# Order of the steps of a routed tile, and how the experts' numbers reach the engines

**Trace summary.** The page is one execution under the profiler, slowest core; times in us unless marked ns, Lnnn a source line. Parts: engine busy times, 40 slices in busy tenths (PEclk is TensorE's granted clock), DMA queues, the critical chain, the costliest instruction groups (busy, mean ns, idle before and its releaser), DMA issues.

```text
span 284.4 us, 8797 instructions
## 1 busy us (share of the span) xinstructions
PE 257.9 (91%) x2323; PEld 215.5 (76%) x2323; DVE 196.7 (69%) x765; ACT 165.1 (58%) x458; POOL 166.5 (59%) x209
## 2 busy tenths in 40 slices
PE   7698969999999999999988579889999999999991
PEld 7573758899899999958434348738898999999880
DVE  3897796889666666516988889847887666666335
ACT  1768475556465665654799786256464656556430
POOL 8667777777454455432635478777777454544600
PEclk9957999999999999999999999999999999999997
DMA  7799933354531101127001102251446511011165
GB/s 228 200 362 357 182 100 93 93 146 117 151 84 40 40 30 39 39 75 251 3 0 37 58 30 87 81 140 61 124 134 153 141 40 40 30 40 37 40 229 225
DMA packets 30582, 31.00 MB, mean 109 GB/s; under 512 B 5060, under 2 KB 23912, under 8 KB 30536
## 3 DMA queue, kind: packets, MB, share of 16 engines
q1 hardware_dynamic: 24928, 20.89, 26.0%
q0 software_dynamic: 4544, 9.38, 10.1%
q10 hardware_dynamic: 1064, 0.16, 0.3%
HBM read 15.90 MB, written 12.42 MB: 100 GB/s over the span
## 4 chain that ended last, share of the span: by engine, by line
PE 59%; POOL 13%; DVE 11%; DMA 7%; issue 5%; ACT 3%; SPq 1%; POOLq 0%; DVEq 0%; ACTq 0%
PE ps L1254 27%; PE ps L1140 10%; PE ps L1142 8%; PE ps L1141 6%; POOL sorted L488 5%; DMA w1raw<-routed 4%; PE ps L1234 3%; DVE bn L743 2%; POOL rstd L459 2%; ACT rows L545 2%; POOL att_r L472 2%; DMA routed<-y,xg 2%; DVE w L808 2%; POOL routed L496 1%; POOL att_r L477 1%
## 5 line engine op out<-in xcount | busy, mean ns | idle before, releaser
L593 ACT ACTIVATE h<-ps,b1T 128x128 f32<-128x128 f32 x312 | 89.2, 368 | 68.3 <-PE ps L1142 65.3
L496 POOL DMA_INDIRECT routed<-y,xg x78 | 74.9, 961 | 57.4 <-DVE y L961 48.8
L1254 PE MATMUL ps<-w,h 128*128 x624 | 89.0, 287 | 0.0
L488 POOL DMA_INDIRECT sorted<-rows,slot x64 | 65.1, 1017 | 25.2 <-issue 19.0
L1254 PEld LDWEIGHTS ps<-w,h 128*128 128x128 f32 x624 | 75.3, 191 | 2.1
L1142 PE MATMUL ps<-xgT,w 128*128 128x128 f16 x312 | 63.8, 223 | 0.0
L1140 PE MATMUL ps<-xgT,w 128*128 128x128 f16 x312 | 62.8, 223 | 0.3
L1141 PE MATMUL ps<-xgT,w 128*128 128x128 f16 x312 | 62.0, 219 | 0.0
L951 DVE CAST xgT<-ps 128x128 f16<-128x128 f32 x78 | 22.5, 288 | 31.0 <-PE ps L1142 25.3
L961 DVE SCALAR_TENSOR_TENSOR y<-ps,xg,y 128x128 f32<-128x128 f32 x78 | 27.4, 351 | 10.8 <-PE ps L1254 6.3
L1140 PEld LDWEIGHTS ps<-xgT,w 128*128 x312 | 30.1, 97 | 6.2 <-issue 2.8
(11 more groups left out here) (163 smaller groups left out, 315.3 us busy)
## 6 DMA issues: line engine op xcount, KB each, us to landing
xg<-sorted SPq DMA_DIRECT2D x78, 65.0 KB
w1raw<-routed SPq DMA_DIRECT2D x8, 512.0 KB, 6.2
w1raw<-in_L_ffn_Wfc SPq DMA_DIRECT2D x1, 2048.0 KB, 12.2
rows<-rows SPq DMA_DIRECT2D x8, 256.0 KB, 5.2
routed<-y,xg POOLq DMA_INDIRECT x78, 2.7
sorted<-pads SPq DMA_DIRECT2D x16, 65.0 KB
xs<-in_L_attn_x SPq DMA_DIRECT2D x4, 256.0 KB, 3.5
sorted<-rows,slot POOLq DMA_INDIRECT x64, 4.4
```

The lines of the kernel that those rows point to most:

```text
L488: pool.indirect_dma_start(out=sorted_dram[layer][:, :], out_offset=bass.IndirectOffsetOnAxis(ap=slot[:, at + t:at + t + 1], axis=0), in_=r ...
L496: pool.indirect_dma_start(out=routed_dram[layer][:, :], out_offset=bass.IndirectOffsetOnAxis(ap=xgt_i[:, i, C:C + 1], axis=0), in_=y[:, i ...
L593: ins = act.activation(h[:, i % H_BUFS, at], bank(i % UP_BANKS)[:, at], ACT.Gelu_apprx_tanh, scale=un_reg, bias=b1T[:, ds(e * J + j, 1)])
L1254: ins = pe.matmul(to, h[:, i % H_BUFS, j * P:(j + 1) * P], w2f[:, ds(e * HID + j * C, C)], start=(j == 0), stop=(j == J - 1))
```

**Timings so far.**

| | us |
|---|---|
| median of three runs | 287.42 (285.98 to 288.4) |
| profiled execution: time, span | 286.23, 284.4 |
| TensorE busy (matmul), share | 257.9, 91% |
| VectorE busy, share | 196.7, 69% |
| ScalarE busy, share | 165.1, 58% |
| GpSimd busy, share | 166.5, 59% |
| down matmuls (L1254), busy | 89.0 |
| up matmuls (L1140, L1141, L1142), busy | 62.8, 62.0, 63.8 |
| turn transposes (L1234), busy | 21.7 |

**Reference program.**

```python
def moe(x):                     # 2048 tokens of 128, 8 experts, top 2
    shared = new_gelu(xf @ Wfc_s + bfc_s) @ Wproj_s + bproj_s
    probs = softmax(xf @ Wr)
    topk_p, topk_i = top_k(probs, 2)          # normalized to sum 1 -> gate
    for e in range(8):
        h = new_gelu(xf @ Wfc[e] + bfc[e]) @ Wproj[e] + bproj[e]
        routed = routed + h * gate[:, e:e + 1]
    return shared + routed
x = x + 0.5 * moe(layernorm(x))
x = x + attn(layernorm(x))      # gates, then h = (1 - z) * h + z * c along time
x = x + 0.5 * moe(layernorm(x))
```

**Modification.** TensorE's order in a step becomes turn i+2, down i-2, up i. The transposes have three PSUM banks and the halves three buffers (before: two), the first product's results two banks (before: three). VectorE evicts tile i-2 and then splits tile i+2 (before: evicts i-3, then splits). The experts' numbers are no longer packed: each is an int32 of its own, and every engine loads them into registers four at a time, still three tiles ahead, with one register for each tile.

```diff
+READ = 4
-UP_BANKS = 3
+UP_BANKS = 2
-TURN_BANKS = (6, 5)
+TURN_BANKS = (6, 5, 7)
-Y_BANKS = (7, 3, 4)
+Y_BANKS = (2, 3, 4)
...
         def read_experts(eng, regs, layer, i):
-            if i in FIRST[0:STAGES]:
-                s = FIRST.index(i)
-                at = slice(s * WORDS, s * WORDS + -(-SIZE[s] // PACK))
+            if i < G and (i - FIRST[stage(i)]) % READ == 0:
+                s = stage(i)
+                n, at = min(READ, FIRST[s + 1] - i), s * TABLE + i - FIRST[s]
                 eng.wait_ge(experts_known, STAGES * layer + s + 1)
-                eng.load(regs[at], tile_word[0:1, at])
+                eng.load(regs[i:i + n], tile_expert[0:1, at:at + n])
 
         def expert(eng, regs, i):
-            at, bit = word(i)
-            return eng.snap((eng.snap(regs[at], min_val=0, max_val=E ** PACK - 1) >> bit) & (E - 1))
+            return eng.snap(regs[i], min_val=0, max_val=E - 1)
...
             def split(layer, i):
                 dve.wait_ge(xg_turned, layer * G + i + 1)
-                if i >= 2:
-                    dve.wait_ge(up_ready, layer * G + i - 1)
...
-                for i in range(G + 3):
-                    if i >= 3:
-                        evict(layer, i - 3, expert(dve, regs, i - 3))
+                for i in range(G + 2):
+                    if i >= 2:
+                        evict(layer, i - 2, expert(dve, regs, i - 2))
...
             def turn(layer, i):
-                else:
-                    pe.wait_ge(xgT_ready, layer * G + i - 1)
...
             def up(layer, i, e):
-                if i + 2 >= G:
-                    pe.wait_ge(xgT_ready, layer * G + i + 1)
+                pe.wait_ge(xgT_ready, layer * G + i + 1)
...
                     if i + 2 < G:
                         turn(layer, i + 2)
+                    if i >= 2:
+                        down(layer, i - 2, e[i - 2])
                     if i < G:
                         e.append(expert(pe, regs, i))
                         up(layer, i, e[i])
-                    if i >= 2:
-                        down(layer, i - 2, e[i - 2])
                     read_experts(pe, regs, layer, i + READ_AHEAD)
```

More of the change, by code:

```diff
@@ L42 @@
 TABLE = 32
-PACK = 8
-WORDS = 4
+READ = 4
 READ_AHEAD = 3
@@ L69 @@
 LAYERS = 2
-assert C == P and E == 8 and SIZE_MAX <= min(TABLE, PACK * WORDS)
+assert C == P and E == 8 and SIZE_MAX <= TABLE and TABLE % READ == 0
 def macaron(nc, x_in, gamma, beta, wg, bg, wc, bc, wfc_s, bfc_s, wproj_s, bproj_s, wr, wfc, bfc, wproj, bproj, out):
@@ L192, in macaron @@
         rt = sb("rt", [P, 2, SIZE_MAX])
-        tile_expert = sb("tile_expert", [P, PACK * WORDS])
-        tile_word = sb("tile_word", [P, STAGES * WORDS], I32)
-        power8 = sb("power8", [P, PACK * WORDS])
+        tile_expert = sb("tile_expert", [P, STAGES * TABLE], I32)
         tile_row = sb("tile_row", [P, STAGES * TABLE], I32)
@@ L204, in macaron @@
         xgt_i = xg[:, 0:G * RW].bitcast(I32).rearrange("p (g w) -> p g w", w=RW)
-        xgT = sb("xgT", [P, 2, 2, P], F16)
+        xgT = sb("xgT", [P, 3, 2, P], F16)
         h = sb("h", [P, H_BUFS, HID])
@@ L297, in stage @@
             return next(s for s in range(STAGES) if i < FIRST[s + 1])
-        def word(i):
-            s = stage(i)
-            return s * WORDS + (i - FIRST[s]) // PACK, 3 * ((i - FIRST[s]) % PACK)
         def read_experts(eng, regs, layer, i):
-            if i in FIRST[0:STAGES]:
-                s = FIRST.index(i)
-                at = slice(s * WORDS, s * WORDS + -(-SIZE[s] // PACK))
+            if i < G and (i - FIRST[stage(i)]) % READ == 0:
+                s = stage(i)
+                n, at = min(READ, FIRST[s + 1] - i), s * TABLE + i - FIRST[s]
                 eng.wait_ge(experts_known, STAGES * layer + s + 1)
-                eng.load(regs[at], tile_word[0:1, at])
+                eng.load(regs[i:i + n], tile_expert[0:1, at:at + n])
         def expert(eng, regs, i):
-            at, bit = word(i)
-            return eng.snap((eng.snap(regs[at], min_val=0, max_val=E ** PACK - 1) >> bit) & (E - 1))
+            return eng.snap(regs[i], min_val=0, max_val=E - 1)
         def runs(layer, i):
@@ L449, in _ @@
             pool.iota(pads_i[:, :, C], [[P, PADS]], base=KN, channel_multiplier=1).then_inc(pads_made, 1)
-            pool.memset(tile_expert[:, :], 0.0)
-            for q in range(PACK):
-                pool.memset(power8[:, :].rearrange("p (w q) -> p w q", q=PACK)[:, :, q:q + 1], float(E ** q))
             def ln_rstd(layer, g):
@@ L527, in _ @@
         def _(act):
-            regs = [act.alloc_register(f"act_expert_{k}") for k in range(STAGES * WORDS)]
+            regs = [act.alloc_register(f"act_expert_{k}") for k in range(G)]
             un_reg = act.alloc_register("act_un")
@@ L738, in _ @@
             link = steps.link
-            regs = [dve.alloc_register(f"dve_expert_{k}") for k in range(STAGES * WORDS)]
+            regs = [dve.alloc_register(f"dve_expert_{k}") for k in range(G)]
             def add_stats(g):
@@ L916, in find_rows @@
                                              ALU.add).then_inc(rows_known, 1)
[L917 to L923, removed]
+                dve.tensor_scalar(tile_expert[:, at], rt[:, 0, 0:n], float(E - 1), None, ALU.min).then_inc(experts_known, 1)
             def take_tiles(s):
@@ L947, in split @@
                 dve.wait_ge(xg_turned, layer * G + i + 1)
-                if i >= 2:
-                    dve.wait_ge(up_ready, layer * G + i - 1)
-                src = bank(TURN_BANKS[i % 2], P)
-                link(dve.tensor_copy(xgT[:, i % 2, 0, :], src))
-                dve.tensor_tensor(xgT[:, i % 2, 1, :], src, xgT[:, i % 2, 0, :], ALU.subtract).then_inc(xgT_ready, 1)
+                src = bank(TURN_BANKS[i % 3], P)
+                link(dve.tensor_copy(xgT[:, i % 3, 0, :], src))
+                dve.tensor_tensor(xgT[:, i % 3, 1, :], src, xgT[:, i % 3, 0, :], ALU.subtract).then_inc(xgT_ready, 1)
             def evict(layer, i, e):
@@ L964, in routed_tiles @@
             def routed_tiles(layer):
-                read_experts(dve, regs, layer, 0)
                 split(layer, 0)
                 split(layer, 1)
-                for i in range(G + 3):
-                    if i >= 3:
-                        evict(layer, i - 3, expert(dve, regs, i - 3))
+                read_experts(dve, regs, layer, 0)
+                for i in range(G + 2):
+                    if i >= 2:
+                        evict(layer, i - 2, expert(dve, regs, i - 2))
+                    if layer == 0 and i < 2:
+                        sh_add(0, i)
                     if i + 2 < G:
                         split(layer, i + 2)
-                    read_experts(dve, regs, layer, i + READ_AHEAD - 3)
-                    if layer == 0 and i < 2:
-                        sh_add(0, i)
+                    read_experts(dve, regs, layer, i + READ_AHEAD - 2)
                     if i == 1:
@@ L1136, in _ @@
         def _(pe):
-            regs = [pe.alloc_register(f"expert_{k}") for k in range(STAGES * WORDS)]
+            regs = [pe.alloc_register(f"expert_{k}") for k in range(G)]
             def three(to, wh, wl, xh, xl):
@@ L1196, in sh_first @@
                     pe.wait_ge(xT_split, layer * NB + g + 1)
-                if g == 2 + layer and j == 1:
-                    pe.wait_ge(y_ready, (layer + 1) * G - 2)
                 if g or j >= 2:
@@ L1231, in turn @@
                     pe.wait_ge(slots_ready, CHOICES[layer] + len(GROUPS[layer]))
-                else:
-                    pe.wait_ge(xgT_ready, layer * G + i - 1)
-                pe.transpose(bank(TURN_BANKS[i % 2], P), xgt[:, i, 0:C], ident[:, :]
+                pe.transpose(bank(TURN_BANKS[i % 3], P), xgt[:, i, 0:C], ident[:, :]
                              ).then_inc(xg_turned, 1)
             def up(layer, i, e):
-                if i + 2 >= G:
-                    pe.wait_ge(xgT_ready, layer * G + i + 1)
+                pe.wait_ge(xgT_ready, layer * G + i + 1)
                 for j in range(J):
                     wh, wl = (w1f[:, ds(e * (2 * HID) + s * HID + j * P, P)] for s in range(2))
-                    ins = three(bank(i % UP_BANKS)[:, j * P:(j + 1) * P], wh, wl, xgT[:, i % 2, 0, :],
-                                xgT[:, i % 2, 1, :])
+                    ins = three(bank(i % UP_BANKS)[:, j * P:(j + 1) * P], wh, wl, xgT[:, i % 3, 0, :],
+                                xgT[:, i % 3, 1, :])
                 ins.then_inc(up_ready, 1)
@@ L1248, in down @@
                 pe.wait_ge(gelu_ready, layer * G + i + 1)
-                if i + 2 >= G:
+                if i + 1 >= G:
                     pe.wait_ge(y_ready, layer * G + i - 2)
```

**After the run.** Change in run time: -4.5%.

| | before | after |
|---|---|---|
| median, us | 287.6 (285.98 to 288.4) | 274.85 (273.44 to 275.12) |
| ratio | | 0.9552, 95% interval 0.9507 to 0.9597 |
| profiled execution: time, span | 286.23, 284.4 | 273.44, 271.7 |
| TensorE busy (matmul) | 257.9, 91% | 246.0, 91% |
| down matmuls, busy | 89.0 | 85.2 |

The change saves 12.75 us. TensorE's matmul share is 91% in both. The chain of waits of the changed kernel, start us, us, what, answers to the earlier trace rows; L1211 is the transpose, L1230 the second product.

The account below looks back on a forecast made before the run. The prediction took TensorE to be fed without a visible gap, its instruction queue nearly as short as its arithmetic, so added register loads would slow it. 287.4 + 16 for loads - 4 given back = 299.4; it predicted 299 us, range 291 to 305.

Parts of the forecast that it names:

- A word costs 0.26 us, so 31 words more in each of two layers cost 16 us: Register loads in the routed loop: 35 words per layer instead of 4, at about 0.26 us each, add 16 us.
- I give back half of 0.1 us per tile, 4 us: TensorE's queue time per tile: dropping shift and mask and moving the transpose recovers half, 4 us over 78 tiles.
- 1.05 us for the second product as arithmetic: Undisturbed tile of 1.97 us in the routed loop: 1.05 us of it was put down to the second product.
- the twelve f16 matmuls, put at 0.72: Same tile: twelve f16 matmuls at 0.06 us each take 0.72 us where the queue keeps up, against 0.81 seen.
- the prediction's strongest case for a faster kernel: Loads overlap queued work and f16 matmuls run at 0.72 us, saving 7 us: 280 us; faster by over 1% given 0.06.
- nothing of a load is hidden: Loads now stand behind the first product, where the queue has least lead, so their full 16 us was counted.
- the new order gives the f16 matmuls more lead: Transpose no longer between second product and first, so f16 matmuls start with more lead; part of the 4 us back.
- VectorE and the gelu do not hold TensorE: Third split buffer and earlier eviction relieve VectorE, no limit before; gelu of about 1.5 us fits its 1.9 us.

**Why the prediction was wrong.**

The forecast was 299 us; the kernel took 274.85. Main cause: TensorE's queue of register operations, waits and loads, not its arithmetic, set the pace of the routed loop, and the change shortened it from 15 such entries per tile to 13. A tile went from 1.94 us, in a stretch without loads, to 1.77 with one load in four tiles; from their first second-product matmul to the last, the two loops took 10.8 us less of the 12.7 by which the span shrank. Changing only how TensorE's queue reads the experts, with the packed words left to VectorE and ScalarE, also gave 13 entries and 280.2 us; the same reading on all three engines gave 279.3. One semaphore wait per tile, nearly always satisfied, put back into the changed kernel gave 14 entries and 283.2.

- **"A word costs 0.26 us, so 31 words more in each of two layers cost 16 us": this step failed.** It drew a line through a load of one word (0.32 us) and one of three (0.85). A load of four takes 0.33 in the median. Inside the loop 20 loads, 7.6 us in all, replace four that took 0.31, 0.32, 0.77 and 0.85, 2.2 us: about +5.4 us, not +16. With three words a load the changed kernel took 286.4 us, such a load 0.88 us in the median of a steady stretch: the price hangs on how many words are asked for and does not grow with each word.
- **"I give back half of 0.1 us per tile, 4 us": this failed by more.** It priced the shift and mask by their listed 0.06 us. In the rows an entry takes 0.03 to 0.06 us, but the next begins 0.13 after it on average. And the shift and mask brought a second entry with them, an operation on the number that they had made. With +5.4 for the loads, the rest of the change must be worth 12.75 + 5.4 = 18 us, 0.23 per tile; two entries at 0.13 would be 0.26.
- **The floor was read from a queue that was already late.** The sum took 1.05 us for the second product as arithmetic because all tiles of the chain had it. It is 0.95 with the same neighbours and a queue in time, 0.89 with the transpose ahead of it; and the twelve f16 matmuls, put at 0.72 where the queue keeps up, take 0.67. That is why even the prediction's strongest case for a faster kernel stopped at 280 us.
- **That nothing of a load is hidden held.** In the changed kernel a tile with a load takes 1.94 us and the one behind it 1.77, where the others take 1.68: 0.35 us for a load of 0.33.
- **That the new order gives the f16 matmuls more lead is not where the gain lies.** The order alone gave 289.5 us against 287.6; undone in the changed kernel, 275.9 against 274.85.
- **That VectorE and the gelu do not hold TensorE held.** After the change the list of waits has 0.9 us in all for products that waited for ScalarE, and 0.3 for f16 matmuls that waited for the split.

```profile
PE ps L1230 <- ACT h L580: 0.9, 2, 0.5
...
PE ps L1120 <- DVE xgT L932: 0.3, 1, 0.3
```

By the count of entries per tile the runs fall into line: with 15 entries 287.6 us before and 289.5 with the order alone changed; with 14, 283.2; with 13, 274.85, 275.9, 279.3 and 280.2. The kernel with three words a load, 286.4 us, has 13 too, but its loads are longer.

The count does not explain the differences among those with 13. The third turn bank and split buffer rid the transpose of its second wait, which was an entry of its own. But with the new reading alone, which keeps that wait, one entry of 59 ns reads the expert's number and makes the first address of the f16 matmuls; in the changed kernel a MOVE takes the number and all the addresses stand beside it. So the 3.4 us between the new reading alone (279.25) and the changed kernel with only the order undone (275.85) are not an entry less. The rows have something of that size: the next entry begins 0.138 us after the one of 59 ns and 0.126 after a wait, but 0.087 after a MOVE and 0.124 after an address. That makes 0.05 us per tile, 4 us over 78 tiles: an estimate from these rows, shown by no run. The third bank with the wait left in and the old order was not tried, nor VectorE's order by itself.

The Trainium skill, "Perfetto Trace Analysis", section "Per-instruction lifecycle", says that for an instruction of the sequencer the profile reports only its execution, not the fetching, the wait and the push around it. The trace agrees in that the listed time is not all: entries listed with 46 ns mostly follow each other at 124 ns.

The same page of the Trainium skill, section "Identifying Dependency Chains", says that an instruction that waits for several engines may get semaphore instructions in front of it for the additional waits. The trace agrees: the changed kernel with the transpose's second wait put back has 74 of them at its transposes.

**What to carry to other kernels.**

Where instructions take their addresses from registers, count the queue's entries per tile and price them by the distance from one to the next, not by their listed length; here a busy row of matmuls that were a little too long each time was the sign that the queue was behind. Do not take the shortest stretch seen for arithmetic as long as the queue is late in every tile. A wait that is nearly always satisfied and a mask on a register are not free there (about 0.12 us an entry in this kernel), and a buffer more that makes a wait needless can pay through the queue: putting the wait back, with the buffer kept, cost 8.3 us.

**What the runs showed of the hardware that was not expected.**

In the changed kernel a register load on TensorE's queue took 0.32 us for one word and 0.33 to 0.52 for four (median 0.33 of 18 loads). A load of three took 0.77 and 0.85 in the kernel before and, with three words a load, 0.77 to 0.97 inside the loops. The last load of the changed kernel's first layer, two words, took 0.63:

```profile
L301 PEldq TENSOR_LOAD <-tile_expert x1: 633/633/633, 105.2 to 105.2; - x1
```

The first matmul of the f32 product behind f16 ones is listed with 372 ns in the kernel before where the others have 275; the product's stretch shrank from 1.05 to 0.95 us as soon as the queue was in time, with the same neighbours. In the steady part of the kernel before, the weights of that first matmul begin to load 7 ns ahead of it; in the changed kernel 72 to 116 ns, and 7 to 21 in the tile behind a register load.

TensorE's busy share did not show any of this: 91% before and after.
